# Passage into the attention items reordered, and the first position of the second feed-forward layer run inside the last two items

## The chip, the cores and the metric

One Trainium2 chip, one core, one launch. The time is device microseconds from the start of the program to its end. Before the change the median of three runs is 1349.64 us (1349.03 to 1350.08).

## The reference

x is 8 sequences of 256 tokens with 512 features, float32 throughout. The layer is a macaron:

- x = x + 0.5 * ffn(layernorm(x))
- x = x + attention(layernorm(x)), with 32 query heads, 8 key and value heads of size 128, rotary positions, a causal mask, and weights that come as 4-bit codes with a scale for each group of 128 inputs: (code - 8) * scale
- x = x + 0.5 * ffn(layernorm(x)), the same weights as the first

ffn(x) is x @ base_W.T plus a mixture of 28 rank-8 adapters: the two largest of 28 gate logits are taken, a softmax over the two gives weights, and each chosen adapter adds twice its weight times (x @ A.T) @ B.T.

## The kernel before, in words

Every product is made of split numbers: an operand a is kept as a_hi (rounded) and a_lo = a - a_hi, and `split_product` (lines 417 to 421) issues three matmuls, hi*hi, lo*hi and hi*lo. So for each operand ScalarE writes the hi half (`split_hi`) and VectorE or GpSimd the lo half (`split_lo`). Each engine has its own program, its instructions run in the order written, and semaphores tie the engines together. There is no scheduler: the order is the source.

The program has three phases.

1. **First feed-forward layer**, 8 positions, one per pair of token tiles (one sequence). `ffn_position` exists on each engine. On TensorE: gate and adapter products (`gate_lora`, 24 matmuls of 252 columns), transposes of the next pair's normalised tokens, the base product (24 matmuls of 512 columns into banks 0 and 1), in it four transposes of the gated adapter values (`hg`), then the second adapter product (12 matmuls). VectorE picks the gates (`gates`, `gate_steps`), updates x (`update`), and does layer-norm statistics (`stats`, `variances`, `root_steps`); ScalarE takes the square root (`root`) and the exponential of the gates, two functions with a table load between them. In positions 3 to 6 the first attention units are already computed (`EARLY`), and behind position 7 two more (`FIRST`): one key and one query unit.
2. **64 items of attention.** An item is one key/value head with its four query heads for one sequence; the head is the outer loop, so the last 8 items (56 to 63) finish sequences 0 to 7 in turn. A unit is the projection of one head for two sequences, 4 groups of 128 inputs, each in a bank of its own; ScalarE evicts the first group (`first_chunk`) and VectorE adds the other three (`chunks`). Keys and queries are then rotated: SyncE swaps the halves by DMA (`swap_halves`, two slots), GpSimd does three operations of 1.3 us (`rotate`). In item i TensorE does `out_project` of item i-1 in two halves, with units a and b between and after them, then `p_transposes(i)`, unit c, `values(i)`, and `scores(i+1)`. ScalarE does the exponentials, `normalise`, the splits of keys and queries for the next item (`scored_hi(i+1)`, which waits for all five rotations of the job), and evictions; VectorE does row maxima, chunks, dequantisation of the output weights and accumulation into x. The last three items have few units or none: item 61 has one, items 62 and 63 none. A group's output weights are dequantised by VectorE (`dequant`), split by ScalarE (`ready`) and by GpSimd (`ready_lo`).
3. **Second feed-forward layer**, the same 8 positions, its weights split in the last items. `first_transposes(1)` and all of position (1, 0) come after item 63; layer-norm statistics of pairs 0 and 1 are taken in items 61 and 62, and their square root, behind a table load, in item 63 ahead of `p_hi`.

`bank_plan` deals the units' groups to PSUM banks: HT = 3, GE = 2, RING = 7 in turn, with some groups lent to banks 0, 1 and 4. A bank is free when its last eviction is done.

Lines that the prediction speaks of: `ffn_position` (TensorE 454, ScalarE 693, VectorE 993), `item` (TensorE 626, ScalarE 792, VectorE 1094), the square root and token normalisation in the last item on ScalarE (823 to 831), the calls around the item loops, and GpSimd's program from 1225 on.

## Time and profile before

| what | value |
| --- | --- |
| median of 3 runs | 1349.64 us |
| profiled execution | 1349.0 us, span 1347.2 us from first to last instruction |
| TensorE matmul busy | 1306.2 us, 97% of the span |
| VectorE busy | 1121.0 us, 83% |
| ScalarE busy | 918.5 us, 68% |
| GpSimd busy | 802.2 us, 60% |
| chain that ended last | PE 87%, DVE 5%, POOL 3%, ACT 3%, issue 1%, DMA 1% |
| mean granted clock of TensorE | 0.995 |

Busy TensorE is modelled from the records of pipelined matmuls. A 512-column matmul shows 0.39 us, but one starts every 0.227 us; so the starts tell the pace, and idle time is what lies between the end of one record and the start of the next.

### The profile page before, as it was taken

Reading aid. Unit: us, or ns where it says so; the run is one execution under the profiler, and the core shown is the slowest. Engines: PE = TensorE matmul, PEld = TensorE weight load, DVE = VectorE, ACT = ScalarE, POOL = GpSimd, SP = SyncE. Lnnn points to the kernel's source line nnn. Section 1 sums busy time; section 2 is a strip of 40 time slices with the busy share of each in tenths; the row PEclk is TensorE's granted clock in tenths of the full one; section 3 lists DMA queues with packets and bytes.
Section 4 is the critical chain, followed back from the end, with each engine's and each line's share of the span. In section 5 each row is a group of like instructions: output and inputs, shape, how many; then the busy total and the mean of one; then the engine's idle time right before and its main releaser. Section 6 shows DMA issues by size and latency. Waiting matters only on the chain.

```text
span 1347.2 us, 21499 instructions
## 1 busy us (share of the span) xinstructions
PE 1306.2 (97%) x7040; PEld 1110.4 (82%) x7040; DVE 1121.0 (83%) x2038; ACT 918.5 (68%) x2464; POOL 802.2 (60%) x652
## 2 busy tenths in 40 slices
PE   6999989999999999999999999999999999998998
PEld 5767777888888888888888888888888888877887
DVE  6677879888988898889888988898889888885664
ACT  4555667776777777777777777777777777776441
POOL 0023376767777777777777777777777776870000
PEclk9999989999999999999999999999999999999999
DMA  6012122312232223222322222223222322210011
GB/s 242 16 40 64 24 63 66 90 42 70 66 83 50 68 66 83 52 65 66 82 56 62 69 79 59 58 69 80 62 57 70 80 62 56 71 40 0 32 48 47
DMA packets 49582, 86.05 MB, mean 64 GB/s; under 512 B 7616, under 2 KB 8512, under 8 KB 49472
## 3 DMA queue, kind: packets, MB, share of 16 engines
q1 hardware_dynamic: 49472, 84.68, 23.4%
q8 instruction: 57, 0.93, 0.3%
q14 instruction: 53, 0.43, 0.1%
HBM read 38.52 MB, written 4.19 MB: 32 GB/s over the span
## 4 chain that ended last, share of the span: by engine, by line
PE 87%; DVE 5%; POOL 3%; ACT 3%; issue 1%; DMA 1%; DVEq 0%; POOLq 0%; SPq 0%; ACTq 0%
PE ps L419 17%; PE ps L420 17%; PE ps L421 17%; PE ps L544 12%; PE ps L545 12%; PE ps L572 4%; PE ps L595 4%; PE ps L588 2%; DVE bn L884 1%; PE ps L553 1%; DVE qT L1048 1%; PE ps L425 1%; POOL swap L1201 1%; POOL qT L1204 1%; POOL qT L1200 1%
## 5 line engine op out<-in xcount | busy, mean ns | idle before, releaser
L1048 DVE SCALAR_TENSOR_TENSOR qT<-ps,qks,qT 128x512 f32<-128x512 f32 x384 | 287.0, 748 | 45.3 <-ACT qT L763 15.9
L544 PE MATMUL ps<-xT_hi,codes 128*128 128x512 f32 x768 | 309.0, 402 | 4.2 <-DVE xT_lo L918 1.9
L545 PE MATMUL ps<-xT_lo,codes 128*128 128x512 f32 x768 | 301.5, 393 | 0.0
L770 ACT ACTIVATE probs<-ps,nmax 128x128 f32<-128x128 f32 (+1 forms) x512 | 209.4, 426 | 113.0 <-DVE nmax L1075 111.8
L1200 POOL TENSOR_TENSOR qT<-qT,cosq 128x512 f32<-128x512 f32 x128 | 165.7, 1295 | 100.3 <-DMA swap<-qT 77.3
L419 PE MATMUL ps<-w_hi,oT_hi 128*128 128x512 f32 (+1 forms) x544 | 216.0, 397 | 2.8 <-DVE oT_lo L918 2.8
L420 PE MATMUL ps<-w_hi,oT_lo 128*128 128x512 f32 (+1 forms) x544 | 212.4, 391 | 0.0
L421 PE MATMUL ps<-w_lo,oT_hi 128*128 128x512 f32 (+1 forms) x544 | 212.1, 390 | 0.0
L675 ACT ACTIVATE oT_hi<-ps 128x512 fp32r<-128x512 f32 (+1 forms) x144 | 86.2, 599 | 166.7 <-PE ps L421 129.4
L780 ACT ACTIVATE probs<-probs,rinv 128x128 f32<-128x128 f32 (+1 forms) x512 | 191.5, 468 | 0.8 <-DVE rinv L1079 0.8
L1200 POOL TENSOR_TENSOR kT<-kT,cosk 128x512 f32<-128x512 f32 x32 | 41.1, 1283 | 232.0 <-DMA swap<-kT 144.0
L544 PEld LDWEIGHTS ps<-xT_hi,codes 128*128 128x128 f32 x768 | 145.4, 189 | 39.2 <-DVE qT L1048 5.4
L1204 POOL TENSOR_TENSOR qT<-qT,swap 128x512 f32<-128x512 f32 x128 | 166.1, 1298 | 19.0 <-POOL swap L1201 0.9
L545 PEld LDWEIGHTS ps<-xT_lo,codes 128*128 128x128 f32 x768 | 145.5, 189 | 27.9
L1201 POOL TENSOR_TENSOR swap<-swap,sinq 128x512 f32<-128x512 f32 x128 | 166.3, 1299 | 0.0
L918 DVE TENSOR_TENSOR pT_lo<-ps,pT_hi 128x512 fp32r<-128x512 f32 (+1 forms) x200 | 130.0, 703 | 4.3 <-ACT pT_hi L675 4.2
L1075 DVE TENSOR_REDUCE nmax<-ps 128x4 f32<-128x512 f32 (+1 forms) x128 | 122.6, 958 | 4.4
L918 DVE TENSOR_TENSOR oT_lo<-ps,oT_hi 128x512 fp32r<-128x512 f32 (+1 forms) x144 | 97.0, 673 | 35.0 <-ACT oT_hi L675 35.0
L419 PEld LDWEIGHTS ps<-w_hi,oT_hi 128*128 128x128 f32 (+1 forms) x544 | 102.3, 188 | 24.5 <-DVE oT_lo L918 4.0
L421 PEld LDWEIGHTS ps<-w_lo,oT_hi 128*128 128x128 f32 (+1 forms) x544 | 102.1, 188 | 21.9
L420 PEld LDWEIGHTS ps<-w_hi,oT_lo 128*128 128x128 f32 (+1 forms) x544 | 102.4, 188 | 18.9
L675 ACT ACTIVATE pT_hi<-ps 128x512 fp32r<-128x512 f32 (+1 forms) x200 | 109.0, 613 | 12.6 <-PE ps L588 10.0
(109 smaller groups left out, 2921.9 us busy)
## 6 DMA issues: line engine op xcount, KB each, us to landing
swap<-qT SPq DMA_DIRECT2D x256, 128.0 KB, 2.3
raw<-qkv_codes SPq DMA_DIRECT2D x48, 256.0 KB, 3.4
swap<-kT SPq DMA_DIRECT2D x64, 128.0 KB, 2.3
raw<-o_codes SPq DMA_DIRECT2D x32, 256.0 KB, 2.9
scl<-o_scales SPq DMA_DIRECT2D x32, 256.0 KB, 3.4
out<-x SPq DMA_DIRECT2D x8, 512.0 KB, 2.8
x<-x_in SPq DMA_DIRECT2D x1, 2560.0 KB, 13.2
qT<-f_weights SPq DMA_DIRECT2D x8, 256.0 KB, 5.8
```

Of the source, the lines that this page charges most:

```text
L419: pe.matmul(to, a_hi, b_hi, start=first, stop=False, skip_group_check=True)
L420: pe.matmul(to, a_lo, b_hi, start=False, stop=False, skip_group_check=True)
L421: return pe.matmul(to, a_hi, b_lo, start=False, stop=last, skip_group_check=True)
L544: pe.matmul(to, codes[:, u, c, :], xT_hi[:, duo, c, :], start=True, stop=False, skip_group_check=True)
L545: pe.matmul(to, codes[:, u, c, :], xT_lo[:, duo, c, :], start=False, stop=True, skip_group_check=True).then_inc(p_done, 1)
L675: act.activation(to, src, ACT.Copy).then_inc(done, 1)
L770: mm = act.activation(probs[:, at:at + w], s_ps[:, at:at + w], ACT.Exp, bias=nmax[:, t, h:h + 1], accum_out=rsum[:, t, h:h + 1])
L780: mm = act.activation(probs[:, at:at + w], probs[:, at:at + w], ACT.Copy, scale=rinv[:, t, h:h + 1])
L918: dve.tensor_tensor(to, src, f32(hi), ALU.subtract).then_inc(done, 1)
L1048: dve.scalar_tensor_tensor(out=to, in0=bank_of((n, c)), scalar=scale_of(n, c), in1=to, op0=ALU.mult, op1=ALU.add).then_inc(ev_done, 1)
L1200: pool.tensor_tensor(q, q, cos[:, :].unsqueeze(1).to_broadcast([P, 2, S]), ALU.mult).then_inc(cosm_done, 1)
L1201: pool.tensor_tensor(o, o, sin[:, :].unsqueeze(1).to_broadcast([P, 2, S]), ALU.mult).then_inc(sinm_done, 1)
```

## The change

It has two parts.

**The passage into the items.** Dequantisation of output weights 0 and 1 (VectorE) moves from the end of position 5 to position 6, between its two hand-ons; that of weight 3 goes between the two FIRST units. ScalarE splits weights 0 and 1 inside position 7, ahead of the second exponentials, and 2 and 3 before item 0 rather than in it. GpSimd does the lo halves of weights 0 and 1 ahead of the second `scored_lo`, and 2 and 3 after the first FIRST rotation. The banks are dealt in another order, so that of the FIRST units the key unit no longer takes RING. In item 1 ScalarE's `scored_hi(2)` moves from before `first_chunk(b)` to after `first_chunk(c)`. In item 2 the six small layer-norm steps of VectorE are spread.

**The second layer's first position.** Statistics of pairs 0, 1 and 2 are taken in items 57, 58 and 59, their square root at the end of item 59, the small steps in items 60 and 61. ScalarE normalises pair 0 and splits its transposes at the end of item 61. TensorE does the transposes of pair 0 at the end of item 61, gate and adapter products and a quarter of the first base half before `p_transposes(62)`, the rest of it after; the second base half before `p_transposes(63)`, and the second adapter product after it. They go to banks 2, 3 and 7. VectorE's gates run in item 62, and `update` of the position after item 63.

```diff
-    free = itertools.cycle((HT, GE, RING, Y0, Y1))
+    free = itertools.cycle((HT, GE, Y0, Y1, RING))
-    ring = itertools.cycle((HT, GE, RING))
+    ring = itertools.cycle((RING, HT, GE))
...
# TensorE, item
+                if i == ITEMS - 2:
+                    pe.wait_ge(vl_done, JOBS)
+                    pe.wait_ge(fl_done, FPIECES)
+                    gate_lora(1, 0)
+                    base(1, 0, 0, range(1))
+                if i == ITEMS - 1:
+                    base(1, 0, 1, range(DC))
                 p_transposes(i)
+                if i == ITEMS - 2:
+                    base(1, 0, 0, range(1, DC))
+                if i == ITEMS - 1:
+                    lora(1, 0)
...
+                if i == ITEMS - 3:
+                    pe.wait_ge(ev_done, 3 * UNITS * JOBS)
+                    first_transposes(1)
...
# TensorE, after the items
-            first_transposes(1)
+            pe.wait_ge(xh_done, PAIRS + 2)
+            for k in range(2):
+                pe.wait_ge(ptl_done[k], ITEMS)
+            transposes(xt_ps, xh[1]).then_inc(xt_done, 1)
             for t in range(HALVES):
                 out_project(ITEMS - 1, t)
-            for p in range(PAIRS):
+            for p in range(1, PAIRS):
                 ffn_position(1, p)
...
# ScalarE, ffn_position, and item
                 if over:
                     normalise(0, 0, range(REP))
+                    for h in range(2):
+                        ready("o", 0, h)
                     exps(0, 1, range(REP))
...
                     normalise(i, 0, range(REP))
+                    if last:
+                        act.wait_ge(ht_done, PAIRS + 1)
+                        split_hi(hT_hi[1], gh_ps1[0:KC, :], hth_done)
                     normalise(i, 1, range(0, 2))
-                if i and not last:
+                if i > 1 and not last:
                     scored_hi(i + 1)
...
-                    for h in range(2, REP):
-                        ready("o", 0, h)
...
-                if last:
-                    root(ROOTS1, 0, 4)
+                if i == ITEMS - 2:
+                    act.wait_ge(gap_done, PAIRS + 1)
+                    act.activation(egap[:, :], gap[:, :], ACT.Exp).then_inc(egap_done, 1)
                 for k in range(3):
                     p_hi(i, k)
                 if c is not None:
                     first_chunk(c)
-                if last:
-                    act.wait_ge(nmr_done, ROOTS1 + 1)
-                    norm(0, xh[1], 0, xh_done)
+                if i == 1:
+                    scored_hi(i + 1)
...
+                if i == ITEMS - 5:
+                    root(ROOTS1, 0, 6)
+                if i == ITEMS - 3:
+                    act.wait_ge(nmr_done, ROOTS1 + 1)
+                    norm(0, xh[1], 0, xh_done)
+                    act.wait_ge(xt_done, PAIRS + 1)
+                    split_hi(fx_hi[1], xt_first[1], fxh_done)
+                if i == ITEMS - 2:
+                    norm(1, xh[1], 2, xh_done)
...
# VectorE, item
+                if i >= ITEMS - 2:
+                    out_lo(i - 1, 1)
...
+                if i == ITEMS - 2:
+                    dve.wait_ge(fxh_done, PAIRS + 1)
+                    split_lo(fx_lo[1], xt_first[1], fx_hi[1], fxl_done)
...
-                if i in (ITEMS - 3, ITEMS - 2):
-                    p = i - (ITEMS - 3)
+                if ITEMS - 7 <= i < ITEMS - 4:
+                    p = i - (ITEMS - 7)
...
-                    if p == 1:
+                    if p == 2:
                         mm.then_inc(bn_done, 1)
-                        variances(ROOTS1, 0, 4)
+                        variances(ROOTS1, 0, 6)
+                if i == ITEMS - 2:
+                    gates(PAIRS + 1)
+                    for _ in range(7):
+                        next(last_gates)
                 if last:
-                    for _ in root_steps(ROOTS1, 0, 4):
+                    dve.wait_ge(hth_done, PAIRS + 1)
+                    split_lo(hT_lo[1], gh_ps1[0:KC, :], hT_hi[1], htl_done)
...
# GpSimd
-            for i in range(2):
-                scored_lo(i)
+            scored_lo(0)
+            for h in range(2):
+                ready_lo("o", 0, h)
+            scored_lo(1)
             for k, r in enumerate(roped(FIRST)):
-                for h in (2 * k, 2 * k + 1):
-                    ready_lo("o", 0, h)
                 rotate(r)
+                if k == 0:
+                    for h in range(2, REP):
+                        ready_lo("o", 0, h)
```

## Rows read from the trace of the kernel before

**Rows 1.** Busy time by stage: stretch, its length, engines' busy us, clock, DMA share, GB/s.
```profile
150.00:190.00 40.00, 31.88 (x141) 24.98 (x142) 31.61 (x48) 23.16 (x59) 28.55 (x23) 0.87 0.22 53
...
270.00:1150.00 880.00, 879.86 (x4741) 754.37 (x4740) 780.60 (x1197) 647.19 (x1865) 645.70 (x521) 1.00 0.26 66
...
1230.00:1250.00 20.00, 17.07 (x91) 14.49 (x90) 11.54 (x42) 10.38 (x17) 0.00 (x0) 0.91 0.00 1
```
**Rows 2.** TensorE's waits, 118 to 215 us: releaser, us in total, times, longest.
```profile
PE ps L595 <- ACT probs L780: 5.4, 1, 5.4
PE ps L544 <- DVE xT_lo L918: 1.9, 1, 1.9
PE ps L419 <- DVE x L984: 0.9, 1, 0.9
```
**Rows 3.** The same view of TensorE, 1180 to 1347 us.
```profile
PE ps L595 <- ACT probs L780: 3.4, 3, 1.5
PE ps L419 <- DVE pT_lo L918: 3.0, 3, 2.3
```
**Rows 4.** Timeline of VectorE in the passage: start, length, instruction, [idle before it].
```profile
118.46 1.28 DVE L1059 SCALAR_TENSOR_TENSOR scl<-raw,scl 128x512 f32<-128x512 int32 x2
...
180.62 1.32 DVE L1059 SCALAR_TENSOR_TENSOR scl<-raw,scl 128x512 f32<-128x512 int32 x1 [2.72 <-DMA scl<-o_scales]
...
187.09 1.88 DVE L918 TENSOR_TENSOR pT_lo<-ps,pT_hi 128x512 fp32r<-128x512 f32 x3
```
**Rows 5.** Timeline of ScalarE in items 1 and 2.
```profile
183.09 0.42 ACT L675 ACTIVATE k_hi<-kT 128x256 fp32r<-128x256 f32 x1 [5.80 <-POOL qT L1204]
...
193.02 1.28 ACT L679 ACT_TABLE_LOAD   x1
...
195.83 0.37 ACT L770 ACTIVATE probs<-ps,nmax 128x128 f32<-128x128 f32 x1
```
**Rows 6.** Timeline of GpSimd in the passage.
```profile
157.69 2.97 POOL L1211 TENSOR_TENSOR w_lo<-scl,w_hi 128x512 fp32r<-128x512 f32 x2
```
**Rows 7.** Timeline of TensorE: the first product of the scores of item 2.
```profile
192.21 1.05 PE L572 MATMUL ps<-kT,qT 128*128 128x128 f32 x8
```
**Rows 8.** Timeline of VectorE: mask additions two items apart; statistics in item 61.
```profile
1007.73 0.69 DVE L1072 TENSOR_TENSOR ps<-ps,mask 128x512 f32<-128x512 f32 x1
...
1041.65 0.69 DVE L1072 TENSOR_TENSOR ps<-ps,mask 128x512 f32<-128x512 f32 x1
...
1075.14 0.69 DVE L1072 TENSOR_TENSOR ps<-ps,mask 128x512 f32<-128x512 f32 x1
...
1202.38 1.28 DVE L884 BATCH_NORM_STATS2 bn<-x 128x6 f32<-128x512 f32 x2
```
**Rows 9.** Timeline of ScalarE from item 60 to the second layer.
```profile
1177.71 0.37 ACT L770 ACTIVATE probs<-ps,nmax 128x128 f32<-128x128 f32 x1 [0.97 <-DVE nmax L1075]
...
1185.60 0.69 ACT L763 ACTIVATE qT<-ps,qks 128x512 f32<-128x512 f32 x1 [0.72 <-PE ps L545]
...
1202.24 0.42 ACT L675 ACTIVATE k_hi<-kT 128x256 fp32r<-128x256 f32 x1 [1.11 <-POOL qT L1204]
...
1230.72 1.28 ACT L679 ACT_TABLE_LOAD   x1
...
1233.56 1.52 ACT L684 ACTIVATE qT<-x,nmr,rstd 128x512 f32<-128x512 f32 x2
...
1238.92 1.03 ACT L675 ACTIVATE xT_hi<-ps 128x1024 fp32r<-128x1024 f32 x1 [0.27 <-PE ps L425]
```
**Rows 10.** Timeline of TensorE in the tail: item 62, `gate_lora(1, 0)` to the next transposes, position (1, 1).
```profile
1210.33 0.48 PE L419 MATMUL ps<-w_hi,oT_hi 128*128 128x512 f32 x1
...
1244.18 0.28 PE L419 MATMUL ps<-xT_hi 128*128 128x252 f32 x1
...
1246.96 0.60 PE L425 MATMUL ps<-ident,qT 128*128 128x128 f32 x4
...
1256.56 0.28 PE L419 MATMUL ps<-xT_hi 128*128 128x252 f32 x1
```

More of the change, by code:

```diff
@@ L110, in bank_plan @@
         if i % 2 and i + 1 < ITEMS:
-            put((None, i // 2 + 1), next(ring))
+            put((None, i // 2 + 1), next(ring) if i // 2 + 1 < JOBS - 1 else RING)
         if i == LAST_TURNED:
@@ L456, in ffn_position @@
                 first, ahead = p == 0, p + 1 < PAIRS
[L457 to L458 removed]
+                if (phase, p) == (1, 1):
+                    pe.wait_ge(upd_done, PAIRS + 1)
                 gate_lora(phase, p)
@@ L475, in ffn_position @@
                 for t in range(2):
[L476 to L486 removed]
+                    base(phase, p, t, range(DC))
                 if ahead and early < 2 * DC:
@@ L497, in ffn_position @@
                     pe.wait_ge(wl_done, FPIECES)
[L498 to L504 removed]
+                lora(phase, p)
                 if phase == 0 and not first:
@@ L507, in ffn_position, with base, lora @@
                     tile_transposes(xt2_ps if ahead else ring_ps, 1)
+            def base(phase, p, t, cs):
+                n = p + phase * PAIRS + 1
+                to = y_ps1[t] if beside(phase, p) else y_ps[t]
+                for c in cs:
+                    if (t, c) == ((1, DC - 1) if phase == 0 else (1, DC // 2)):
+                        pe.wait_ge(hg_done, n)
+                        early_read(phase, p - 1, 1)
+                        at_ht = gh_ps1 if beside(phase, p) else ht_ps
+                        for k in range(4):
+                            mm = pe.transpose(at_ht[0:KC, k * P:(k + 1) * P], hg[phase][:, k * KC:(k + 1) * KC], ident[:, :])
+                        mm.then_inc(ht_done, 1)
+                    if phase == 0 and p == 0 and t == 0:
+                        pe.wait_ge(wl_done, (F_BASE[c] + D) // W)
+                    mm = split_product(to, tokens(phase, t, c), weights(phase, F_BASE[c], D), c == 0, False)
+                if (t, cs[-1]) == (1, DC - 1):
+                    mm.then_inc(base_done, 1)
+            def lora(phase, p):
+                pe.wait_ge(htl_done, p + phase * PAIRS + 1)
+                for t in range(2):
+                    to = y_ps1[t] if beside(phase, p) else y_ps[t]
+                    for c in range(2):
+                        at = (2 * t + c) * P
+                        mm = split_product(to, (hT_hi[phase][:, at:at + P], hT_lo[phase][:, at:at + P]),
+                                           weights(phase, F_LORA[c], D, KC), False, c == 1)
+                mm.then_inc(ffn_done, 1)
             def tile_transposes(to, t, src=xh2[0]):
@@ L870, in _ @@
             scored_hi(1)
-            for h in range(2):
+            for h in range(2, REP):
                 ready("o", 0, h)
@@ L874, in _ @@
                 item(i)
-            act.wait_ge(xt_done, PAIRS + 1)
-            split_hi(fx_hi[1], xt_first[1], fxh_done)
-            norm(1, xh[1], 2, xh_done)
-            for p in range(PAIRS):
+            act.wait_ge(xt_done, PAIRS + 2)
+            split_hi(fx_hi[1], xt_ps, fxh_done)
+            norm(2, xh[1], 4, xh_done)
+            for p in range(1, PAIRS):
                 ffn_position(1, p)
@@ L1002, in ffn_position @@
                         mm = stats(p + 2, 0, k)
-                if not first:
+                if not first and (phase, p) != (1, 1):
                     update(n - 1)
@@ L1108, in item @@
                 if i == LAST_TURNED:
-                    for _ in range(3):
-                        next(last_steps)
+                    next(last_steps)
+                if i == ITEMS - 4:
+                    next(tail_steps)
                 if a is not None:
                     chunks(a)
+                if i == LAST_TURNED:
+                    next(last_steps)
                 for kind, g, k in ready_in(i):
@@ L1132, in item @@
                         pass
-                if b is not None:
-                    chunks(b)
-                if i == 0:
-                    values_lo(0)
-                for k in range(3):
-                    p_lo(i, k)
-                if c is not None:
-                    chunks(c, (1, 2))
-                out_lo(i, 0)
                 if c is not None:
@@ L1175, in _ @@
                     chunks(n)
-                for h in {PAIRS - 3: (0, 1), PAIRS - 2: (2,)}.get(p, ()):
-                    dequant("o", 0, h)
-            for n in FIRST:
-                chunks(n)
+                if p == PAIRS - 2:
+                    dequant("o", 0, 2)
+            chunks(FIRST[0])
             dequant("o", 0, REP - 1)
+            chunks(FIRST[1])
             last_steps = root_steps(PAIRS + 2, 2, 4)
+            tail_steps = root_steps(ROOTS1, 0, 6)
+            last_gates = gate_steps(PAIRS + 1)
             for i in range(ITEMS):
                 item(i)
-            dve.wait_ge(fxh_done, PAIRS + 1)
-            split_lo(fx_lo[1], xt_first[1], fx_hi[1], fxl_done)
+            update(PAIRS + 1)
+            dve.wait_ge(fxh_done, PAIRS + 2)
+            split_lo(fx_lo[1], xt_ps, fx_hi[1], fxl_done)
             for t in range(HALVES):
                 accumulate(ITEMS - 1, t)
-            for p in range(PAIRS + 1):
+            for p in range(1, PAIRS + 1):
                 ffn_position(1, p)
```

130 lines of the change are left out of this document (76 added, 54 removed).

## Prediction

> **What bounds the kernel now.** I read the busy time by stage first. From 270 to 1150 us TensorE is busy 879.86 of 880 us at full clock [rows 1]: in the steady items nothing but fewer matmuls would help, and the change removes none. The loss lies in two places. From 150 to 190 us TensorE is busy 31.9 of 40 us at a mean clock of 0.87, and from 1230 to 1250 us it is busy 17.1 of 20 us at 0.91 [rows 1]. Next I read whom TensorE waited for. In the passage it is one wait of 5.4 us for ScalarE's normalised probabilities, one of 1.9 us for `xT_lo` and one of 0.9 us for the update of x [rows 2]. In the tail it is 3.4 us for probabilities and 3.0 us for `pT_lo`, three waits each, the longest 2.3 us [rows 3]. Then I read the timelines of the engines that it waited for.
>
> The 5.4 us: in item 1 ScalarE stands 5.80 us at `k_hi`, waiting for a rotation on GpSimd [rows 5]. That is `scored_hi(2)`. Behind it in ScalarE's queue stand the last two heads of `normalise(1, 1)`, for which `p_transposes(1)` waits. The 2.3 us: in item 63 a table load of 1.28 us starts at 1230.72 [rows 9], for a square root, ahead of `p_hi(63)`; and in these last items no unit lies under the softmax.
>
> **The passage, step by step.** (a) Two dequantisations, 1.28 us, end just as the update of position 5 begins, and TensorE waits 0.9 us for that update [rows 2, 4]. They move into position 6, where VectorE waits for ScalarE between its hand-ons, so they are hidden; without that cover they would cost their 1.28 us there. The next thing late after the 0.9 us would be the gates, which start earlier too. I take -0.9; bounds +0.4 (gap gone, cover gone) and -1.3 (the 1.28 us whole).
>
> (b) The FIRST units. ScalarE gets two splits (0.6 us each, about 1.1 us together) ahead of the second exponentials, and `xT_lo` of the seventh sequence's second tile comes that much later. TensorE has two more groups to do before it needs it, since the key unit takes banks 0 and 1 in place of RING: 4 matmuls, 0.9 us. So the wait of 1.9 us stays near 2 us, two groups later, and the slow clock behind it stays. I take 0; bounds -1.0 (splits hidden) and +1.1 (other order worth nothing). Behind it VectorE's chunks set the pace, and the dequantisation that moves between the two units fills a gap.
>
> (c) GpSimd's chain. The pair of `w_lo` at 157.69, 2.97 us [rows 6], stood ahead of the rotations; it now goes into GpSimd's idle time in front. From there to the release of `k_hi` GpSimd works without a break, so the fifth rotation of the job ends about 2.8 us earlier, near 180.3 (before: 183.1 [rows 5]). (Times from here on are on the old time axis, without (a).)
>
> (d) ScalarE no longer stands there. `normalise(1, 1)` is done near 179.6, and `p_transposes(1)` can follow unit b at once: the 5.4 us go. What is late next is VectorE. It waits 2.72 us for the scales of the next output weights, landed at 180.62, and its first `pT_lo` starts at 187.09 [rows 4]: 6.5 us of one dequantisation, one accumulation, statistics, variances and three chunks, of which 0.4 us was waiting for the late `first_chunk(b)`. SyncE issues that load behind the swap of the ninth rotation, which waits for a slot until the seventh is done; so the load follows GpSimd's chain and lands about 2.6 us earlier, at 178.0. Then `pT_lo` starts at 178.0 + 6.1 = 184.1 and is usable at 184.7. `values(1)` is nine matmuls paced by three `pT_lo` 0.6 us apart: they end near 187.1, and the scores of item 2, before at 192.21 [rows 7], start there. The added waits, new place of `scored_hi(2)`: behind it stand only the evictions of `values(1)`, not ready by then. That is -5.1. TensorE's wait shrinks to some 3 us spread over unit c and `values(1)`; if its clock still falls to 1.2 GHz behind it, nine matmuls at half pace cost up to 2 us, some of it under the `pT_lo`: -3.8. I take -4.6. Bounds: -2.5, if the scales land when they did, and -7.4 (5.4 plus 2.0 of clock), if they never matter.
>
> (e) Item 2: ScalarE's two table loads, from 193.02 to the first exponential at 195.83, 2.81 us [rows 5], stay. Six small steps of 0.2 us are spread; what VectorE gains ahead of `p_lo(2)`, ScalarE's late normalisation of the last pair gives back. 0, bounds -0.8 and +0.8.
>
> Passage: -0.9 + 0 - 4.6 + 0 = -5.5.
>
> **The tail, step by step.** (f) Items 57 to 59 each get statistics of one pair, 1.28 us [rows 8], on VectorE between the accumulation and chunks b. Is there room? Two items with dequantisations take 33.92 us, the two after them, with none, 33.49 us [rows 8]; so 1.1 us more on VectorE in an item costs TensorE about 0.2 us. Items 57 to 59 have no dequantisation, so their statistics cost about what that does: 0.2 each for 57 and 58. Item 59 gets the variances of six tiles on top, 0.6 us: 0.7. Together +1.1.
>
> (g) The square root now stands at the end of item 59, between ScalarE's last split and the exponentials of item 60, with a table load on each side. The sequence took 2.81 us in item 2 [rows 5]; ScalarE had 0.97 us free there [rows 9], so the exponentials start 1.85 us late, and a further 0.72 us free before `first_chunk(b)` [rows 9] leaves 1.1 us of wait at `p_transposes(60)`. But in item 61 ScalarE waits 1.11 us for GpSimd's rotation [rows 9], and TensorE behind it: what item 60 loses is taken from that wait. GpSimd's chain itself moves only with (f). (f) and (g) together: +1.6; bounds +0.2 and +3.6 (all of it seen: 1.1 + 1.85 + 0.65).
>
> The Trainium skill (ScalarE: Activation LUTs, What ACT_TABLE_LOAD costs) gives each switch of table set 1283 ns of load and 1380 ns of drain, 2.66 us in all. By that the pair would take 5.3 us rather than 2.81, `p_transposes(60)` would wait 3.6 us, and the sum would be an estimated 2.5 us worse. The pair in item 2 shows the loads alone, 1.28 us each, and I go by the row.
>
> (h) Items 61 to 63. From 1210.33 (item 62) to 1256.56 (position (1, 1)) are 46.2 us [rows 10]. The work of TensorE in it is the same before and after; only its order changes. Of the waits in rows 3, 1.7 us lie in item 61 and 4.7 us here; the clock of 0.91 over 20 us [rows 1] means 3.6 us at 1.2 GHz, 1.8 us lost. So 6.5 us can be won. What is left of them:
> Item 62: ScalarE's `norm` of 1.52 us and split of 1.03 us [rows 9] come before the exponentials, which start 2.2 us late, at 1212.4; the probabilities are done near 1219.8. TensorE now has under them eight transposes (0.8), `gate_lora` (from 1244.18 to 1246.96, 2.8 us [rows 10]) and three wide matmuls (0.7): it reaches `p_transposes(62)` near 1220.2. No wait, with 0.4 us to spare. Nine matmuls (2.1 us) then cover gates and `p_lo` on VectorE.
> Item 63: TensorE reaches `p_transposes(63)` near 1237.1. ScalarE did its exponentials by 1232.8 and the first four heads by 1234.0, then waits for the four transposes inside the base product until 1235.7, splits, and does the second four heads by 1238.0. The second group of transposes waits 0.6 us. Twelve matmuls of `lora` (2.7 us) cover `p_hi` and `p_lo`. The table load is gone from here.
> After item 63 eight transposes and `out_project(63)` (5.4 us) cover the update and the split of pair 1.
> Left: 0.6 us, no slow clock: -5.9. Bounds: 0, if each wait comes back behind its filler, and -6.5.
>
> Tail: +1.6 - 5.9 = -4.3. Positions 1 to 7 of the second layer lose nothing and win nothing.
>
> **Sum.** -5.5 - 4.3 = -9.8 us. The profiled execution took 1349.0 us (span 1347.2), so 1339.2; the median of the runs is 0.6 us above it: 1339.8. A difference under 0.2%, 2.7 us, can't be told from none.
>
> **Rivals.**
> Forecast, both parts pay: 0.60, its own range 1336.5 to 1343.
> R1, the scales keep VectorE late: (d) at -2.5. For it: 2.72 us of waiting for that load is in rows 4, and if SyncE's order holds it back it lands when it did. Against: nothing else stands before it in that queue. -9.8 + 2.1 = -7.7, 1341.9, and with (b) at +1.1, 1343.0. 0.14.
> R2, the table loads cost more at item 60 than rows 5 say, or item 59's VectorE work is seen twice: tail +2.0 to +2.5, 1342. The drain named above would do that. 0.08.
> R3, nothing measurable: the waits of the passage come back in the units behind it (chunks on VectorE bound) and (h) gives half. -9.8 + 4.6 + 3.0 = -2.2, 1347.4. For it: VectorE is busy 31.6 of 40 us there [rows 1]. Against: the 5.4 us wait is not VectorE's. 0.06.
> R4, slower: the softmax chain of items 62 and 63. Every step of the position on ScalarE and VectorE stands in their queues ahead of the probabilities, and TensorE's waits there were for just these [rows 3]. If TensorE's filler does not lie under them, (h) is 0 and the steps are added: 2.2 us in item 62, 2.2 us in item 63 for the wait on the transposes and the split, 1.5 us of gates ahead of `p_lo(62)`, and (f), (g) in full at 3.6 us: +9.5. With the passage's -5.5 that is +4.0, 1353.6. It decides from +8.2 in the tail on. Against: 3.5 us of matmuls go ahead of `p_transposes(62)`. 0.03.
> R5, more: (d) at -6.5 and (f), (g) at +0.3 since the item 61 wait takes all: -13, 1336.6 and below. 0.09.
>
> **The numbers.** The likeliest is 1339.8. Range 1335 to 1345.5: it leaves out R3, R4 and the end of R5. Faster by over 0.2%: all but most of R3, and R4: 0.92. Within: 0.05. Slower: 0.03.
>
> **What would show it.** In the changed profile: no wait of TensorE for probabilities in item 1 above 1 us, and waits for `pT_lo` or chunks of some 3 us there in its place; the scales' wait on VectorE under 1.5 us; the scores of item 2 some 5.5 us earlier. ScalarE's table pair ahead of item 60 at 2.8 us, and a wait of about 1 us at `p_transposes(60)`, a smaller one than before in item 61. From item 62 to position (1, 1) about 40.3 us, clock 1.00 throughout, waits under 1 us. I am wrong if the scores of item 2 come less than 3 us earlier, if the stretch from item 62 takes over 43 us, or if the items between 270 and 1150 us change their pace by the new order of the banks.

## The result and the profile after

| what | before | after |
| --- | --- | --- |
| median of 5 runs | 1349.64 us | 1342.59 us (1341.09 to 1344.46) |
| ratio | | 0.9949, 95% interval 0.9938 to 0.996 |
| profiled execution, span | 1349.0, 1347.2 us | 1342.8, 1341.0 us |
| TensorE, VectorE busy | 1306.2, 1121.0 us | 1304.6, 1120.3 us |
| mean granted clock | 0.995 | 0.997 |

The change takes 7.0 us from the median and 6.2 us from the profiled execution, where 9.8 had been forecast (1339.8 us for the median). The time lies in the range (1335 to 1345.5); of the profiled execution's gain 3.6 us are missing, and have to be found.

The busy time by stage answers to [rows 1]; columns: stretch, its length, busy time and instructions of TensorE, its weight load, VectorE, ScalarE and GpSimd, then granted clock, share of DMA, GB/s. The kernel after:

```profile
150.00:190.00 40.00, 34.98 (x170) 27.98 (x170) 33.83 (x54) 24.77 (x62) 30.79 (x25) 0.91 0.25 60
270.00:1150.00 880.00, 879.64 (x4738) 753.55 (x4737) 781.00 (x1199) 645.62 (x1860) 645.50 (x521) 1.00 0.26 66
1230.00:1250.00 20.00, 19.55 (x99) 16.19 (x98) 9.83 (x14) 12.02 (x28) 0.00 (x0) 1.00 0.07 27
```

The steady items are as full as they were. TensorE is busy 3.1 us longer in the passage window and 2.5 us longer in the last one, at a higher clock in both. Whom TensorE waited for, first from 118 to 215 us (beside [rows 2]), then from 1170 us to the end (beside [rows 3]; columns: engine and line that waited, for whom, us in total, times, longest):

```profile
PE ps L428 <- DVE pT_lo L967: 2.1, 2, 1.3
PE ps L564 <- DVE xT_lo L967: 2.0, 1, 2.0
PE ps L531 <- ACT probs L719: 1.4, 1, 1.4
PE ps L564 <- DVE kT L1108: 1.1, 1, 1.1
PE ps L564 <- DVE x L1126: 0.9, 1, 0.9
PE ps L428 <- DVE oT_lo L967: 0.6, 2, 0.3
...
PE ps L564 <- DVE v_lo L967: 1.0, 1, 1.0
PE ps L608 <- DVE vT L1108: 1.0, 1, 1.0
PE ps L428 <- DVE pT_lo L967: 1.0, 2, 0.8
PE ps L615 <- ACT probs L819: 0.7, 2, 0.4
```

The wait of 5.4 us is gone, the one for `xT_lo` is as long as it was. In item 1 there stand `x`, `kT` and one `pT_lo` of 0.8 us instead, 2.8 us together. Three waits come where none was forecast: 1.4 us at L531 (the normalised tokens in item 2), 1.0 us for `v_lo` and 1.0 us for `vT` in items 60 and 61.

Waits don't add up over a stretch that also has filler and two clocks. So I follow a landmark: when TensorE starts the scores of an item, in each kernel against the kernel before (us, minus is earlier; the starts before are 136.45 for item 0, 192.21 for item 2 [rows 7], 1124.57 for item 57). The last column is the difference of the spans.

| kernel | item 0 | item 2 | item 4 | item 57 | item 60 | item 62 | end |
| --- | --- | --- | --- | --- | --- | --- | --- |
| after | -1.0 | -4.8 | -3.5 | -3.2 | -0.5 | +0.5 | -6.2 |
| passage_alone | -1.9 | -4.4 | -3.1 | -2.7 | -2.7 | -2.8 | -4.3 |
| tail_alone | -0.2 | -0.1 | -0.2 | +0.5 | +3.2 | +4.5 | -2.2 |
| steps_together | -0.8 | -4.5 | -4.6 | -4.2 | -1.5 | -0.8 | -7.6 |
| small_stats | -1.2 | -6.3 | -5.0 | -4.5 | -4.2 | -3.4 | -10.2 |
| no_table | -1.1 | -6.3 | -5.0 | -4.5 | -1.8 | -1.4 | -8.1 |
| late_root | -1.4 | -6.6 | -5.2 | -4.9 | -3.3 | -2.8 | -9.5 |
| split_stats | -1.6 | -6.3 | -5.1 | -4.2 | -2.6 | -1.0 | -7.7 |
| better | -1.1 | -6.2 | -6.2 | -6.3 | -6.3 | -5.4 | -12.2 |
| better_again | -1.3 | -3.7 | -3.6 | -3.7 | -3.7 | -3.0 | -9.7 |
| better_ready_later | -2.3 | -4.5 | -4.5 | -4.6 | -4.5 | -3.8 | -10.5 |
| pool_back | -1.7 | -3.4 | -2.1 | -1.5 | +1.2 | +1.6 | -5.1 |
| scored_back | -0.6 | -2.6 | -1.3 | -0.4 | +2.4 | +3.4 | -3.3 |

Each row is one execution, and the first columns have a spread: item 0 comes 0.6 to 1.9 us earlier in the ten kernels whose code up to there is the changed one's. From item 0 to item 1, which the table leaves out, the twelve kernels with the passage's edits are alike: 30.0 to 30.1 us, against 31.6 before and 31.4 in tail_alone.

Row one in steps: the passage wins 4.8 up to item 2; items 2 and 3 give 1.3 back; items 57 to 61 give 3.7 back; the last stretch wins 6.7. The experiments, all of them edits of the changed kernel unless said, take these four apart.

### The profile page after: what moved, and what is told of

Read it like the earlier page. It is cut to its first block, busy times and chain, and to the rows that moved or that the text cites. A ratio compares the mean times of both kernels' runs of the same rounds, so it can differ in the third digit from the quotient of the medians.

```text
span 1341.0 us, 21494 instructions
## 1 busy us (share of the span) xinstructions
PE 1304.6 (97%) x7040; PEld 1108.5 (83%) x7040; DVE 1120.3 (84%) x2031; ACT 917.2 (68%) x2463; POOL 802.4 (60%) x652
## 4 chain that ended last, share of the span: by engine, by line
PE 85%; DVE 8%; ACT 3%; issue 1%; POOL 1%; DMA 1%; SPq 0%; DVEq 0%; ACTq 0%; POOLq 0%
PE ps L428 17%; PE ps L429 17%; PE ps L430 17%; PE ps L564 12%; PE ps L565 12%; PE ps L592 4%; PE ps L615 4%; PE ps L608 2%; DVE qT L1108 2%; DVE bn L933 1%; PE ps L573 1%; ACT probs L809 1%; PE ps L434 1%; DVE pT_lo L967 1%; PE ps L511 1%
## 5 line engine op out<-in xcount | busy, mean ns | idle before, releaser
L710 ACT ACTIVATE oT_hi<-ps 128x512 fp32r<-128x512 f32 (+1 forms) x136 | 81.3, 598 | 145.5 <-PE ps L430 138.3
L809 ACT ACTIVATION_READ_ACCUMULATOR probs<-ps,nmax 128x1 f32 x512 | 106.5, 208 | 0.0
```

The source lines that it names most:

```text
L710: act.activation(to, src, ACT.Copy).then_inc(done, 1)
L809: mm = act.activation(probs[:, at:at + w], s_ps[:, at:at + w], ACT.Exp, bias=nmax[:, t, h:h + 1], accum_out=rsum[:, t, h:h + 1])
```

## The experiments

### Each part alone

passage_alone is the kernel before with the passage's edits only; tail_alone is the changed kernel without them.

> Only the passage's reordering, the tail as before. Theory A (the two parts don't touch each other, and the passage gives what the landmarks say): the scores of item 3 start 5.0 us earlier than before, those of item 4 and all later ones 3.4 us earlier, and the time is 3.4 us below before (some 1346.2). Theory B (the passage's gain was 5.5 us, as predicted, and the new tail ate part of it): scores of items 4 to 56 still 3.4 us earlier but the total more than 4.5 us below before. Theory C (parts overlap): total within 1.5 us of before.

> Only the second layer's first position in the last items, the passage as before. Theory A: items 57 to 61 lose 3.7 us, items 62 to position (1, 1) win 6.7 us, in all 3.0 us below before (some 1346.6). Theory B (the prediction's: items 57 to 61 lose 1.6 us, and the rest of the 3.7 us in the changed kernel came with the new order of the banks or with the passage): 5 us below before. The loss from the scores of item 57 to those of item 62 tells them apart: 3.7 us against 1.6 us.

Measured: passage_alone 1344.64 us, ratio 0.9968 (0.9956 to 0.998); tail_alone 1346.07 us, 0.998 (0.9971 to 0.999), beside 1348.25 us for the kernel before. Theory A holds for both, with 3.6 us for the 3.4 and, in tail_alone, 2.2 us for the 3.0. So both parts pay, and by the table they hardly touch each other: the passage's 1.3 us given back in items 2 and 3 are in passage_alone too, and the loss from item 57 to 62 is 4.0 us in tail_alone, 3.7 after. One thing is in passage_alone for which its edits can't be the reason: 1.6 us won behind item 62, where its code is that of before. Its window there, beside the 17.07 us and the clock of 0.91 in [rows 1]:

```profile
1230.00:1250.00 20.00, 18.63 (x104) 16.03 (x105) 11.95 (x41) 8.43 (x14) 0.00 (x0) 1.00 0.00 1
```

The same waits stand before it (probabilities 3.3 us, `pT_lo` 3.0 us, the longest 2.3), but in this execution the clock stayed at 1.00. So it is in part a matter of the execution what the clock takes behind a wait.

### The small steps of item 2

```diff
                 if i == LAST_TURNED:
-                    next(last_steps)
+                    for _ in range(3):
+                        next(last_steps)
...
                 if i == LAST_TURNED:
-                    next(last_steps)
+                    for _ in last_steps:
+                        pass
```

steps_together: three steps at the start, three ahead of chunks b, the other places dropped.

> The changed kernel with the six small layer-norm steps of item 2 in two groups of three again, as before. Theory A (the spread steps each wait behind GpSimd on VectorE and bring the normalisation of the last pair late, so that TensorE waits 1.4 us for its transposes and 1.3 us for pT_lo): TensorE's wait for ScalarE's normalised tokens goes, that for pT_lo falls to 0.8 us, and the kernel is 1.0 to 1.6 us faster than the changed one (1341.3). Theory B (spreading paid off for the chunks, and the late normalisation comes from the earlier start of item 2): no faster, or slower by up to 0.8 us, with the wait moved to the chunks.

Measured: 1340.44 us, 0.9942 (0.9925 to 0.9959), an interval that overlaps the changed kernel's (0.9938 to 0.996); from item 2 to item 4 it loses nothing (after: 1.3 us), as theory A has it. VectorE's steps in the timeline (columns: start, duration, engine, line, operation, out<-in, shape; in brackets the idle time before it and for whom), in the kernel after, then what GpSimd did beside them, and the two who waited:

```profile
195.02 0.13 DVE L947 RECIPROCAL ln_r<-ln_s 128x2 f32<-128x2 f32 x1
197.95 0.60 DVE L950 TENSOR_TENSOR ln_t<-ln_r 128x2 f32<-128x2 f32 x1
199.68 0.64 DVE L953 TENSOR_TENSOR ln_s<-ln_t,ln_v 128x2 f32<-128x2 f32 x1
202.61 0.95 DVE L956 TENSOR_SCALAR ln_t<-ln_s 128x2 f32<-128x2 f32 x1
207.38 1.10 DVE L959 TENSOR_TENSOR rstd<-ln_r,ln_t 128x2 f32<-128x2 f32 x1
208.51 0.16 DVE L962 SCALAR_TENSOR_TENSOR nmr<-mv,rstd 128x2 f32<-128x2 f32 x1
...
194.64 1.29 POOL L1304 TENSOR_TENSOR w_lo<-scl,w_hi 128x512 fp32r<-128x512 f32 x1
197.80 0.73 POOL L1314 TENSOR_TENSOR k_lo<-kT,k_hi 128x256 fp32r<-128x256 f32 x1 [1.87 <-ACT k_hi L710]
202.26 1.27 POOL L1294 TENSOR_TENSOR swap<-swap,sinq 128x512 f32<-128x512 f32 x1
207.17 1.29 POOL L1294 TENSOR_TENSOR swap<-swap,sinq 128x512 f32<-128x512 f32 x1
...
208.71 1.52 ACT L719 ACTIVATE probs<-x,nmr,rstd 128x512 f32<-128x512 f32 x2 [1.48 <-DVE nmr L962]
210.28 1.09 PE L531 MATMUL ps<-ident,probs 128*128 128x128 f32 x8 [1.36 <-ACT probs L719]
```

Of these operations on two numbers per partition the one that falls between two of GpSimd's takes 0.16 us, and the others last until the running one of GpSimd ends: 197.95 + 0.60 = 198.55 against 198.53, 202.61 + 0.95 = 203.56 against 203.53, 207.38 + 1.10 = 208.48 against 208.46. The first of the six steps, the reciprocal, was not held: 0.13 us, while `w_lo` ran to 195.93. Spread out, the other five cost 3.45 us; the last ones came 1.5 us too late for ScalarE, and TensorE stood 1.36 us. With the steps together (the same view of steps_together) GpSimd was idle from 200.00 to 202.15 us, and the last three ran in it:

```profile
195.60 1.22 DVE L953 TENSOR_TENSOR ln_s<-ln_t,ln_v 128x2 f32<-128x2 f32 x1
201.07 0.15 DVE L956 TENSOR_SCALAR ln_t<-ln_s 128x2 f32<-128x2 f32 x1
201.26 0.16 DVE L959 TENSOR_TENSOR rstd<-ln_r,ln_t 128x2 f32<-128x2 f32 x1
201.46 0.16 DVE L962 SCALAR_TENSOR_TENSOR nmr<-mv,rstd 128x2 f32<-128x2 f32 x1
```

The trace of the kernel before had one such step too, beside `w_lo` (200.02 + 1.29 = 201.31), and the next in the open; VectorE and GpSimd there:

```profile
200.15 1.18 DVE L904 TENSOR_TENSOR ln_s<-ln_t,ln_v 128x2 f32<-128x2 f32 x1
200.02 1.29 POOL L1211 TENSOR_TENSOR w_lo<-scl,w_hi 128x512 fp32r<-128x512 f32 x1
205.64 0.15 DVE L907 TENSOR_SCALAR ln_t<-ln_s 128x2 f32<-128x2 f32 x1
```

The Trainium skill (SBUF — State Buffer, Who interferes with whom) states that a VectorE instruction with two inputs in SBUF contends with a GpSimd one that reads SBUF, that the port pair they share is an exclusive lock, and of VectorE's 2-port modes that whoever issues first has the pair for the whole instruction. The rows with two such inputs agree to within 0.03 us. The one of 0.95 us is a `tensor_scalar` with a single tensor as input, and waited all the same; the section names that operation among those that can contend, in a 2-port mode, and no trace here shows the mode.

### The statistics and the square root of items 57 to 60

Four edits: small_stats takes the statistics over 8 of 512 columns; split_stats takes those of a pair's first tile ahead of chunks a; no_table turns the square root into a copy, so the table pair goes; late_root puts variances, square root and the small steps behind it one item later.

```diff
# small_stats
-                        mm = stats(p, 2 * p, k)
+                        mm = dve.bn_stats(bn[:, 2 * p + k, :], x[:, (2 * p + k) * D:(2 * p + k) * D + 8])
# split_stats
+                    dve.wait_ge(acc_done[0], i)
+                    stats(p, 2 * p, 0)
# no_table
-                act.activation(ln_s[:, lo:hi], ln_v[:, lo:hi], ACT.Sqrt).then_inc(root_done, 1)
+                act.activation(ln_s[:, lo:hi], ln_v[:, lo:hi], ACT.Copy if c == ROOTS1 else ACT.Sqrt).then_inc(root_done, 1)
# late_root
-                if i == ITEMS - 5:
+                if i == ITEMS - 4:
                     root(ROOTS1, 0, 6)
...
```

> The changed kernel with the six statistics of items 57 to 59 over 8 of 512 columns, so that VectorE is given back 1.1 us in each of these items; what is left out is the statistics of the other columns, in the second layer's first three pairs. Theory A (VectorE's added work is what items 57 to 61 lose, some 2 of 3.7 us): the loss from the scores of item 57 to those of item 62 falls from 3.7 to about 1.5 us, the kernel is 2 us faster than the changed one. Theory B (the table loads lose most of it): the loss falls by less than 0.8 us.

> The changed kernel with each item's statistics in two halves, the first tile's ahead of chunks a, where VectorE waits 0.47 us for ScalarE, the second's ahead of chunks b as now. Theory A (what counts is the work that stands ahead of chunks b, and the first half falls into VectorE's idle time): scores of items 58 and 59 start 0.1 to 0.2 us later each rather than 0.5 us, the loss to item 62 falls by 1 us. Theory B (VectorE's total work in the item counts, wherever it stands): no difference above 0.3 us.

> The changed kernel with ScalarE's square root of the second layer's first three pairs replaced by a copy, so that neither table load stands between item 59 and item 60; what is left out is that square root. Theory A (statistics cost 2.7 us of the 3.7, the table pair the rest, which adds up only partly): the loss from the scores of item 57 to those of item 62 falls from 3.7 to about 2.7 us, and TensorE's wait for v_lo in item 60 goes. Theory B (the table pair alone loses 2 us or more, and the small statistics only gave it room): the loss falls to 1.7 us or less.

> The changed kernel with variances, square root and small steps one item later: variances in item 60, the table pair at the end of item 60, the small steps in item 61. Theory A (ScalarE stands 1.86 us free before the exponentials of item 61 against 0.97 us in item 60, and the variances no longer stand ahead of the chunks of item 59): the loss from the scores of item 57 to those of item 62 falls to 2.0 to 3.0 us. Theory B (item 61 has no unit under its softmax, so the table pair is seen there in full): it stays at 3.7 us or grows.

Measured: 1338.73 us, 0.993 (0.9913 to 0.9946); 1342.13, 0.9954 (0.9938 to 0.9971); 1340.78, 0.995 (0.9933 to 0.9968); 1340.27, 0.994 (0.9923 to 0.9957). None of these intervals is clear of the changed kernel's (0.9938 to 0.996), the first by the least; the landmarks are sharper. Loss from item 57 to item 62, us:

| after | tail_alone | split_stats | no_table | late_root | small_stats |
| --- | --- | --- | --- | --- | --- |
| 3.7 | 4.0 | 3.2 | 3.1 | 2.1 | 1.1 |

Item by item the kernel after loses 0.5, 0.5, 1.7 and 1.4, and wins 0.35 in item 61. The statistics are the larger cause: without their length 2.7 of the 3.7 are gone, with the table pair still there. Item 59's, with what VectorE did behind them, in the kernel after:

```profile
1166.77 1.29 DVE L933 BATCH_NORM_STATS2 bn<-x 128x6 f32<-128x512 f32 x2
1168.09 0.51 DVE L938 BATCH_NORM_AGGREGATE mv<-bn 128x2 f32<-128x6 f32 x6
1168.64 0.52 DVE L941 TENSOR_SCALAR ln_v<-mv 128x6 f32<-128x6 f32 x1
1169.07 2.45 DVE L1108 SCALAR_TENSOR_TENSOR kT<-ps,qks,kT 128x512 f32<-128x512 f32 x3
1171.44 1.88 DVE L967 TENSOR_TENSOR pT_lo<-ps,pT_hi 128x512 fp32r<-128x512 f32 x3
```

2.3 us stand ahead of chunks b and `p_lo`, for which TensorE waits 0.8 us at `values`. Where they stand matters: split_stats makes the same statistics cost 0.0 in items 57 and 58 instead of 0.5 each. In item 59 it still loses 1.5. So the loss to item 62 falls by 0.5 us, between its two theories; the other three come out nearer to theory A. late_root, whose item 59 has the statistics but not the variances, loses 0.55 there: the two short rows behind the statistics cost TensorE 1.1 us.

The table pair itself is as long as forecast. ScalarE, the kernel after:

```profile
1176.28 1.28 ACT L714 ACT_TABLE_LOAD   x1
1177.57 0.21 ACT L714 ACTIVATE ln_s<-ln_v 128x6 f32<-128x6 f32 x1
1177.80 1.28 ACT L809 ACT_TABLE_LOAD   x1
1179.09 0.37 ACT L809 ACTIVATE probs<-ps,nmax 128x128 f32<-128x128 f32 x1
```

From 1176.28 to 1179.09 are 2.81 us, to the hundredth what item 2 took [rows 5], and no drain is seen in it. Taking the pair away brings only 0.6 us (3.7 to 3.1): item 60 loses 0.0 instead of 1.4, but item 61 now loses 0.4 where it won 0.35. It removes the wait for `v_lo`, but in item 61 another comes; TensorE's waits from 1170 us, no_table and then late_root:

```profile
PE ps L615 <- ACT probs L819: 2.2, 2, 1.8
PE ps L428 <- DVE pT_lo L967: 1.0, 2, 0.8
PE ps L608 <- DVE vT L1108: 0.3, 1, 0.3
...
PE ps L608 <- DVE vT L1108: 1.3, 1, 1.3
PE ps L428 <- DVE pT_lo L967: 0.8, 1, 0.8
PE ps L615 <- ACT probs L819: 0.7, 2, 0.4
```

The 1.8 us is item 61's old wait behind `k_hi` and GpSimd [rows 3, 9]: the items ahead can't give TensorE time that GpSimd's chain doesn't give. late_root puts the pair behind item 60's splits, where ScalarE otherwise stands 1.86 us for the row maxima of item 61, and takes the variances out of item 59; the two together save 1.6 us. The effects overlap (small_stats and late_root would take 2.7 + 1.6 = 4.3 us away, more than the 3.7 there are), so no exact share of each is claimed.

### What in the passage carried the gain

pool_back restores GpSimd's old order; scored_back puts `scored_hi(2)` back ahead of `first_chunk(b)`.

```diff
# pool_back
-            scored_lo(0)
-            for h in range(2):
-                ready_lo("o", 0, h)
-            scored_lo(1)
+            for i in range(2):
+                scored_lo(i)
             for k, r in enumerate(roped(FIRST)):
+                for h in (2 * k, 2 * k + 1):
+                    ready_lo("o", 0, h)
                 rotate(r)
-                if k == 0:
-                    for h in range(2, REP):
-                        ready_lo("o", 0, h)
# scored_back
-                if i > 1 and not last:
+                if i and not last:
                     scored_hi(i + 1)
...
                     first_chunk(c)
-                if i == 1:
-                    scored_hi(i + 1)
```

> The changed kernel with GpSimd's program of the passage in its old order: the lo halves of weights 0 and 1 after the second scored_lo, ahead of the first rotation. Theory A (GpSimd's chain sets when the swap slots come free, so when SyncE issues the scales' load that VectorE waits for in item 1): the seventh rotation ends and the load is issued 2 to 2.8 us later, and the scores of item 2 start 2 to 2.6 us later than in the changed kernel. Theory B (only ScalarE's old place of scored_hi(2) mattered): the scores of item 2 start at most 0.5 us later.

> The changed kernel with ScalarE's scored_hi(2) at its old place in item 1, ahead of first_chunk(b). Theory A (of the passage's gain at the scores of item 2, the moved split carries what GpSimd's earlier chain does not): ScalarE stands for the rotations until about 180 us, TensorE waits some 3 us for the probabilities, VectorE's chunks b start no earlier than 180.5, so that the scores of item 2 start about 1.5 us later than in the changed kernel. Theory B (the moved split carries nearly all): they start 3.5 us or more later.

Measured: pool_back 1345.38 us, 0.997 (0.9957 to 0.9983); scored_back 1343.59 us, 0.9959 (0.9946 to 0.9972). The scores of item 2 start 1.4 and 2.1 us later than in the changed kernel: the first lies between its two theories, the second by its theory A. From item 0 to item 2 the changed kernel wins 3.7 us, pool_back 1.7, scored_back 2.1. The clocks differ (0.94, 0.66, 0.57 at 180 to 184 us, then 0.63, 0.50, 0.58). What each brings back: VectorE at the scales in pool_back, ScalarE at `k_hi` in scored_back, and both in the kernel after:

```profile
179.32 0.69 DVE L1119 SCALAR_TENSOR_TENSOR scl<-raw,scl 128x512 f32<-128x512 int32 x1 [4.59 <-DMA scl<-o_scales]
```

```profile
180.12 0.42 ACT L710 ACTIVATE k_hi<-kT 128x256 fp32r<-128x256 f32 x1 [4.82 <-POOL qT L1295]
```

```profile
176.97 1.56 DVE L1119 SCALAR_TENSOR_TENSOR scl<-raw,scl 128x512 f32<-128x512 int32 x1 [1.55 <-DMA scl<-o_scales]
181.09 0.43 ACT L710 ACTIVATE k_hi<-kT 128x256 fp32r<-128x256 f32 x1
```

With the old order of GpSimd the swaps, and the load of the scales behind them in SyncE's queue, come 2.0 us later counted from item 0, and VectorE waits 4.59 us; TensorE waits 3.0 us for x there, against 0.9 in the kernel after. About 1 us of it is not the order's: this load started at 174.68 and took 4.6 us to VectorE's start, in the other thirteen executions 3.2 to 3.8. With the old place of `scored_hi(2)` ScalarE stands 4.82 us, and TensorE's wait for the probabilities is back:

```profile
PE ps L615 <- ACT probs L819: 4.5, 1, 4.5
```

So each edit removes a wait that the other leaves. What each is worth in time, these two executions don't show. 1.5 of the 3.7 us were won before item 1, in these kernels too; from item 1 to item 2 the changed kernel wins 2.2 us, pool_back 0.2 and scored_back 0.6, but passage_alone, better_again and better_ready_later, which have both edits, win only 0.7 to 1.0 there in executions where the clock fell to 0.50 to 0.55. And the intervals of both ratios overlap the changed kernel's.

### The three edits that give back, together

better is steps_together, split_stats and late_root in one, and was run a second time as better_again; better_ready_later adds one edit of the FIRST units to it: the two splits behind the last hand-on, so that `xT_lo` comes as early as it can.

```diff
                     normalise(0, 0, range(REP))
-                    for h in range(2):
-                        ready("o", 0, h)
                     exps(0, 1, range(REP))
...
+                if over:
+                    for h in range(2):
+                        ready("o", 0, h)
```

> The changed kernel with the steps of item 2 in two groups, the statistics split, and the square root one item later. If the three act on different waits: steps -1.1 us, split -1.0, late root -1.0, in all 3 us below the changed kernel, 9.5 to 10 us below before, with the loss from item 57 to item 62 at 1.5 to 2 us. If split and late root work on the same slack of VectorE: 2 us below the changed kernel.

> The kernel called better, timed in more rounds: 1336 to 1338 us, 0.8% to 1.0% below before. The clock behind TensorE's waits in item 1 is 1.00 in some executions and near 0.6 in others; where it is low the scores of item 3 and all later start about 1.5 us later.

> The kernel called better with ScalarE's splits of output weights 0 and 1 behind the second exponentials and the last hand-on of position 7 instead of ahead of them. Theory A (behind the FIRST units VectorE's chunks set the pace, so TensorE's wait for xT_lo costs nothing): that wait falls from 2.0 to 0.9 us, and the scores of item 1 and of item 2 start no more than 0.4 us earlier. Theory B (the wait is on the path): they start 1.1 us earlier, and the kernel gains as much.

Measured: better 1336.6 us, 0.9915 (0.9899 to 0.9932); again 1338.04 us, 0.9916 (0.9903 to 0.993). This beats both kernels, the one before by 0.85% and the changed one by 0.34% (0.9915 / 0.9949 = 0.9966), about 4.5 us. It is the best version of this study. It loses 0.0 from item 2 to 4 and 0.9 from 57 to 62 (0.8 again). The third, 1338.3 us, 0.9917 (0.9902 to 0.9933), is no faster, as theory A has it: the wait for `xT_lo` falls from 2.0 to 1.0 us, and from scores 0 to 1 the shift is 1.51 us against 1.48 to 1.53; in that execution TensorE waits 0.9 us for the chunks of `qT` instead. So VectorE's chunks behind it set the pace.

better and better_again are the same program, and their shifts at item 2 are 2.5 us apart; in the second the scales landed 0.7 us later, and the clock fell behind it (0.50 at 184 to 188 us, against 1.00). The delay begins with the first swap of a key, for which GpSimd waits; first better, then better_again:

```profile
157.13 1.28 POOL L1288 TENSOR_TENSOR kT<-kT,cosk 128x512 f32<-128x512 f32 x1 [0.48 <-DMA swap<-kT]
```

```profile
157.88 1.29 POOL L1288 TENSOR_TENSOR kT<-kT,cosk 128x512 f32<-128x512 f32 x1 [1.46 <-DMA swap<-kT]
```

From there GpSimd works without a break until about 180 us, and TensorE's wait for x in item 1 grows with it: where GpSimd waited 0.5 us it is 0.8 to 0.9, with 0.9 in split_stats 1.2, with 1.3, 1.5 and 1.7 in passage_alone, better_again and better_ready_later 1.7, 1.8 and 2.1 (scored_back and pool_back have other code there). In those last three the clock fell each time. The kernel after and small_stats are a cleaner pair: up to item 57 they have the same code, and in item 1 the same waits, 0.9, 1.1 and 0.8 us. Their windows, first after, then small_stats:

```profile
180.00:184.00 4.00, 1.99 (x7) 0.71 (x6) 3.72 (x9) 2.05 (x5) 1.97 (x2) 0.94 0.00 0
184.00:188.00 4.00, 4.00 (x14) 3.29 (x15) 3.63 (x6) 0.94 (x2) 1.85 (x2) 0.63 0.31 72
```

```profile
180.00:184.00 4.00, 1.98 (x7) 0.86 (x6) 3.72 (x9) 1.90 (x5) 1.98 (x2) 1.00 0.00 0
184.00:188.00 4.00, 4.00 (x28) 3.64 (x28) 3.90 (x7) 2.48 (x3) 2.04 (x2) 1.00 0.31 72
```

TensorE is busy alike, 2.0 of 4 us and then 4.0 of 4, but does 14 matmuls in the second window against 28: part of it at 1.2 GHz, against 2.4 throughout. From item 0 to item 2 that makes 3.7 us won against 5.1.

## Why the forecast was right, and where its steps missed

- **(a)** Right: 0.9 us forecast, 1.0 at item 0, and the wait for the update of x is gone from the rows. The size is one execution's; the same code shows 0.6 to 1.9.
- **(b)** Right on the wait, missed on the stretch. The wait for `xT_lo` is 1.99 us two groups later, and better_ready_later shows that shortening it wins nothing. But from item 0 to item 1 it was 0 with a bound of -1.0, and is -1.5 in all twelve kernels with the passage's edits. TensorE's wait of 0.5 us for the chunks of `qT` there is gone; no run takes the rest apart.
- **(c) and (d)** Right in mechanism. VectorE's chain sets the start of item 2: scales and first `pT_lo`, at 176.97 and 183.09 us, are at 178.0 and 184.1 on the old axis, both as forecast, and (b)'s 1.5 us don't add to it. The scales are issued 3.4 us earlier (173.39 against 176.83; 3.5 forecast, with (a)), VectorE waits 1.55 us for them (under 1.5 forecast), and TensorE's waits of item 1 are spread over `x`, `kT` and `pT_lo`, 2.8 us (some 3 forecast). In size the forecast had two cases, -3.8 where the clock falls and -5.1 where it stays, and took -4.6 between them. The profiled execution after shows -3.7 at a clock of 0.63; small_stats, no_table, late_root and better, at 1.00, show -5.1, split_stats -4.8. So 0.9 us of the 3.6 missing come from the choice of a middle value between two states of the clock. Nor do the two cases cover all: with the same edits passage_alone, better_again and better_ready_later show -2.5, -2.4 and -2.2, as the first key swap landed late and the clock fell for longer. R1 fell: the scales were early in these too.
- **(e)** Missed. It was 0 with bounds of 0.8, and cost 1.3 us (4.8 to 3.5). The six steps were priced at 0.2 us; spread, four of them ran beside GpSimd and took 0.6 to 1.1 us each. The trace of before had one of 1.18 us among those of 0.16; I took the price from the short ones. And the late normalisation of the last pair, counted as a give-back of VectorE's gain, was TensorE's next wait.
- **(f) and (g)** Missed in size: +1.6 forecast, +3.7 measured, just over the upper bound of +3.6. Three terms of it: the 0.2 us for 1.3 us of statistics was taken from dequantisations, which stand elsewhere in the item, and was 0.5 ahead of chunks b (0.0 where split_stats puts half of it ahead of chunks a); item 59 was 1.7, not 0.7; and item 61's old wait took in 0.35 us, not the 0.6 that the sum counts on, as there a wait for `vT`, 1.02 us, came in place of the one for the probabilities. Of the wait of about 1 us at `p_transposes(60)` 1.0 us came, for `v_lo` in the unit ahead of it. The pair of 2.81 us was right, and so was going by the row against the rule with the drain. R2 named the place (item 59's work seen) but priced it too low.
- **(h)** Right, a little better than forecast: -6.7 against -5.9, just past the bound of -6.5. Item 62 has no wait, item 63 one of 0.45 us (0.6 forecast), and the clock is 1.00. The forecast counted 6.5 us of waits and clock that could be won; 6.7 were. From item 62 (now with the second layer's first transposes ahead, at 1210.93) to position (1, 1) at 1250.35 are 39.4 us (about 40.3 forecast), and in every kernel with the tail's edits item 62 to the end wins 6.7 to 6.8 us. As passage_alone shows, 1.6 us of it is a fall of the clock that the kernel before doesn't have in every execution. R4 fell with it: the filler does lie under the softmax.

The sum: forecast -0.9 - 4.6 + 0 + 1.6 - 5.9 = -9.8; measured -1.0 - 3.7 + 1.3 + 3.7 - 6.7, and +0.2 in items 4 to 57, = -6.2. Of the 3.6 between them 0.9 are (d), where the clock fell, 1.3 the spread steps, 2.1 the statistics with the square root and 0.2 the drift, less 0.1 from (a) and 0.8 from (h). That the time was met to 0.2% is due in part to errors of both signs. R3 and R4 did not come, R5's larger (d) was not seen either, at any clock.

## What to carry to other kernels

In a pipeline that is full on one engine for 880 of 1341 us, the gains lie where it begins and ends: independent work put under the late chain won 6.7 us here (up to 1.6 of it may be the clock's), and shortening GpSimd's chain and moving what waits for it behind the work that doesn't, with the new order of the FIRST units, 2.2 to 5.1 by the execution. What is added to a helper engine for this is not free because that engine shows idle time: price it by its place in the item, look for who is queued behind it, and try it in two pieces at two places. Small dependent steps belong together, where the engine that shares their ports is idle.

## What the runs showed of the hardware that I had not expected

- A VectorE operation of the small steps, on two or six numbers per partition, takes 0.16 us or as long as GpSimd's running one still takes, up to 1.2 us, and ends within 0.03 us of it (item 2 above; 1191.43 + 0.98 = 1192.41 against GpSimd's 1192.38 in item 60); the reciprocal among them was not held. It also goes the other way: behind the scales' operation at 176.97, which took 1.56 us instead of 0.69, GpSimd's took 1.53 us instead of 1.3.
- The granted clock behind the same waits differs between executions: of 14 profiled ones 5 show 1.00 at 184 to 188 us and 9 show 0.50 to 0.63, also where the code and the waits in front are the same (after and small_stats), which is worth 1.4 us. A longer wait goes with it (it fell in all three executions that waited 1.7 to 2.1 us for x, and in two of the seven that waited 0.8 to 1.2), but so may the chip: no_table, late_root, split_stats and better, run together on one, all show 1.00, and the four run together on another all show 0.50 to 0.58. Why it falls in one and not in the other is open; no run here varied it by itself.
- The same transfer lands at different times: from the issue of the first key swap's second half to GpSimd's start are 2.4 us in better and after, 3.4 in better_again, the same program as better. On a chain without slack that moved everything behind it.
- Two table loads around one short function take 2.81 us in both places, and removing them brought 0.6 us: the price of a stall is what is late behind it, not its length.
